# Four result tiles and eight block tiles, gate ahead of rank in the routing, and filler rows written by SyncE

## The diff under test

The result tiles go from two to four and the block tiles from six to eight; the new ones lie in `chunks`, which the expert stages don't use otherwise. In routing A, TensorE issues the gate of sequence i ahead of turning sequence i+1, and VectorE places sequence i-1 in the middle of the gate chain of sequence i. The six zero-row stores of each routing move from GpSimd (indirect, one address for each partition) to SyncE (one contiguous block at an address read into a register).

```diff
-        NXB = 6
-        xb = [fq[:, n * 2 * ROW:(n + 1) * 2 * ROW].rearrange("p (b r) -> p b r", b=2) for n in range(NXB)]
+        NXB, NACC = 8, 4
+        xb = [fq[:, n * 2 * ROW:(n + 1) * 2 * ROW].rearrange("p (b r) -> p b r", b=2) for n in range(6)]
...
+        acc += [chunks[:, 2 * n * D:2 * (n + 1) * D].rearrange("p (t n) -> p t n", t=2) for n in range(2)]
+        xb += [chunks[:, 4 * D + n * 2 * ROW:4 * D + (n + 1) * 2 * ROW].rearrange("p (b r) -> p b r", b=2) for n in range(2)]
...
+            def fill_up(k):
+
+                eng.wait_ge(sem[f"fill_placed_{k}"], at(f"fill_placed_{k}", 0))
+                for n in range(NPAIR):
+                    r = eng.value_load(fill_at[k][0:1, n:n + 1], min_val=0, max_val=NPAIR * CAPB - P)
+                    eng.dma_start(sorted_[bass.ds(r, P), :], fill[:, :]).then_inc(sem[f"filled_{k}"], 16)
+
             def load_unit(k, s):
                 n = FIRST[k] + s
                 eng.wait_ge(sem["b_turned"], at("b_turned", n - NXB))
-                eng.wait_ge(sem[f"token_stored_{n % 2}"], at(f"token_stored_{n % 2}", n // 2 - NXB // 2))
+                eng.wait_ge(sem[f"token_stored_{n % NACC}"], at(f"token_stored_{n % NACC}", (n - NXB) // NACC))
...
+            eng.wait_ge(sem["pool_setup"], NPOOL_FIRST)
+            fill_up("A")
             eng.wait_ge(sem["table_ready_A"], at("table_ready_A", 0))
...
+            fill_up("B")
             eng.wait_ge(sem["table_ready_B"], at("table_ready_B", 0))
...
             sort_rows("A", NSEQ - 1)
-            fill_up("A")
...
             sort_rows("B", NSEQ - 1)
-            fill_up("B")
...
-                    eng.wait_ge(sem[f"token_stored_{m % 2}"], at(f"token_stored_{m % 2}", m // 2 - 1))
+                    eng.wait_ge(sem[f"token_stored_{m % NACC}"], at(f"token_stored_{m % NACC}", m // NACC - 1))
...
-                eng.tensor_scalar(fill_at[k][:, :], end[:, :], number[:, 0:1], None, ALU.add).then_inc(sem[f"fill_placed_{k}"], 1)
+                eng.tensor_copy(fill_at[k][:, :], end[:, :]).then_inc(sem[f"fill_placed_{k}"], 1)
...
-                chain("A", i)
+                chain("A", i, (0, 1))
                 if i >= 1:
                     positions("A", i - 1, a0_rank(i - 1))
+                chain("A", i, (2, 3, 4))
...
             for i in range(NSEQ):
-                if i + 1 < NSEQ:
-                    a0_turn(i + 1)
                 eng.wait_ge(sem["x_high_A"], at("x_high_A", i))
                 eng.wait_ge(sem["gate_step_A"], at("gate_step_A", i - 2, 1))
                 gate(a0_gate(i), xg["A"][i % 2]).then_inc(sem["gate_ready_A"], 1)
+                if i + 1 < NSEQ:
+                    a0_turn(i + 1)
```

More of the change, by code:

```diff
@@ L82, in macaron_kernel @@
         ids = sb("ids", [P, NSEQ * T], i32)
-        number = sb("number", [P, 1])
         fill = sb("fill", [P, ROW])
@@ L147, in macaron_kernel @@
         fq = qsa[:, :].bitcast(fp32)
-        NXB = 6
-        xb = [fq[:, n * 2 * ROW:(n + 1) * 2 * ROW].rearrange("p (b r) -> p b r", b=2) for n in range(NXB)]
-        o_ = 2 * NXB * ROW
+        NXB, NACC = 8, 4
+        xb = [fq[:, n * 2 * ROW:(n + 1) * 2 * ROW].rearrange("p (b r) -> p b r", b=2) for n in range(6)]
+        o_ = 2 * 6 * ROW
         g1b, g2b, be2b = [fq[:, o_ + m * NEXP * D:o_ + (m + 1) * NEXP * D].rearrange("p (e n) -> p e n", e=NEXP)
@@ L215, in macaron_kernel @@
         for m in range(2):
+            mk(f"parts_stored_{m}", 32)
+        for m in range(NACC):
             mk(f"token_stored_{m}", 32)
-            mk(f"parts_stored_{m}", 32)
         for m in range(NXIN):
@@ L420, in macaron_kernel @@
         NPOOL_A0 = NPOOL_FIRST + 23
-        NPOOL = NPOOL_A0 + 24
+        NPOOL = NPOOL_A0 + 23
         NDVE_BIAS = 1
@@ L484, in _ @@
                 load_unit("A", s)
-            for n in (NU - 2, NU - 1):
-                eng.wait_ge(sem[f"token_stored_{n % 2}"], at(f"token_stored_{n % 2}", n // 2))
+            for n in range(NU - NACC, NU):
+                eng.wait_ge(sem[f"token_stored_{n % NACC}"], at(f"token_stored_{n % NACC}", n // NACC))
             def load_x1(i):
@@ L544, in _ @@
                 load_unit("B", s)
-            for n in (2 * NU - 2, 2 * NU - 1):
-                eng.wait_ge(sem[f"token_stored_{n % 2}"], at(f"token_stored_{n % 2}", n // 2))
+            for n in range(2 * NU - NACC, 2 * NU):
+                eng.wait_ge(sem[f"token_stored_{n % NACC}"], at(f"token_stored_{n % NACC}", n // NACC))
         @block.gpsimd
@@ L597, in sort_rows @@
                                            oob_is_err=False).then_inc(sem[f"rows_sorted_{k}{m}"], 16)
[L599 to L605, removed]
             def rest_of_setup():
@@ L628, in more_setup @@
                 step(eng.tensor_copy(count[:, :], counti[:, :]))
-                step(eng.tensor_copy(number[:, :], ids[:, 0:1]))
                 step(eng.memset(sums[:, :, :], 0.0))
@@ L699, in ffn @@
                     eng.wait_ge(sem["sum_first"], at("sum_first", m))
-                    eng.tensor_tensor(acc[m % 2], acc[m % 2], v[:, :, 1, :], ALU.add).then_inc(sem["summed"], 1)
+                    eng.tensor_tensor(acc[m % NACC], acc[m % NACC], v[:, :, 1, :], ALU.add).then_inc(sem["summed"], 1)
                 if 0 <= s - 2 < NU:
@@ L717, in ffn @@
                         eng.indirect_dma_start(by_token, bass.IndirectOffsetOnAxis(
-                            ap=xb[m % NXB][:, b, CI:CI + 1].bitcast(i32), axis=0), acc[m % 2][:, b, :], None,
-                            bounds_check=NTOK - 1, oob_is_err=False).then_inc(sem[f"token_stored_{m % 2}"], 16)
+                            ap=xb[m % NXB][:, b, CI:CI + 1].bitcast(i32), axis=0), acc[m % NACC][:, b, :], None,
+                            bounds_check=NTOK - 1, oob_is_err=False).then_inc(sem[f"token_stored_{m % NACC}"], 16)
             for s in range(NU + 3):
@@ L867, in ffn @@
                     m = n - 2
-                    eng.wait_ge(sem[f"token_stored_{m % 2}"], at(f"token_stored_{m % 2}", m // 2 - 1))
+                    eng.wait_ge(sem[f"token_stored_{m % NACC}"], at(f"token_stored_{m % NACC}", m // NACC - 1))
                     for b in range(2):
-                        ins = eng.activation(acc[m % 2][:, b, :], xb[m % NXB][:, b, 0:D], ACT.Identity,
+                        ins = eng.activation(acc[m % NACC][:, b, :], xb[m % NXB][:, b, 0:D], ACT.Identity,
                                              bias=xb[m % NXB][:, b, CM:CM + 1], scale=xb[m % NXB][:, b, CS:CS + 1])
@@ L1236, in ffn @@
                     eng.wait_ge(sem["z_scaled"], at("z_scaled", m))
-                    eng.tensor_tensor(acc[m % 2], acc[m % 2], v[:, :, 0, :], ALU.add).then_inc(sem["sum_first"], 1)
+                    eng.tensor_tensor(acc[m % NACC], acc[m % NACC], v[:, :, 0, :], ALU.add).then_inc(sem["sum_first"], 1)
                 if s < NU:
@@ L1253, in ffn @@
                             ins = eng.scalar_tensor_tensor(
-                                out=acc[m % 2][:, b:b + 1, :], in0=be2b[:, bass.ds(held[m][b][j], 1), :],
-                                scalar=xb[m % NXB][:, b, CW + j:CW + j + 1], in1=acc[m % 2][:, b:b + 1, :],
+                                out=acc[m % NACC][:, b:b + 1, :], in0=be2b[:, bass.ds(held[m][b][j], 1), :],
+                                scalar=xb[m % NXB][:, b, CW + j:CW + j + 1], in1=acc[m % NACC][:, b:b + 1, :],
                                 op0=ALU.mult, op1=ALU.add)
```

## What the kernel has to compute

```python
x = x + 0.5 * _L0_ffn_ref(_layernorm(x), gate_W, gate_b, W1, b1, g1, be1, W2, b2, g2, be2)
x = x + _L0_attn_ref(_layernorm(x), Wq, Wkv, Wo)          # 16 heads of 16, causal softmax
x = x + 0.5 * _L0_ffn_ref(_layernorm(x), ...)             # the same weights again

def _L0_ffn_ref(x, ...):
    gate_scores = xf @ gate_W + gate_b
    topk_scores, topk_idx = jax.lax.top_k(gate_scores, 2)
    weights = jax.nn.softmax(topk_scores, axis=-1)
    def expert(w1, bb1, gg1, bbe1, w2, bb2, gg2, bbe2):
        h = jax.nn.relu(_layernorm(xf @ w1 + bb1, gg1, bbe1))
        return _layernorm(h @ w2 + bb2, gg2, bbe2)
    ...
    return sum(weights * exp_out) + xf
```

## Baseline

| what | value |
|---|---|
| time, median of 3 runs | 1980.12 us (1970.88 to 1986.14) |
| profiled execution: time, span | 1984.36 us, 1982.6 us |
| busy share of the span: PE, DVE, ACT, POOL | 82%, 67%, 57%, 53% |
| chain that ended last: PE, issue, ACT, DVE, DMA, POOL | 45%, 12%, 11%, 10%, 10%, 9% |
| stores of results to their tokens on that chain | 7% |
| routing A, until the first unit's product | 0 to 219 us |
| expert stage A, then attention | from 219 us, from about 550 us |
| expert stage B, until the end | from 1633 us |

### Its profile

How to read it: one execution, slowest core, us unless ns; L and a number is a source line. 1 busy time by engine, 2 the same in 40 slices (tenths; PEclk the granted TensorE clock), 3 DMA queues, 4 the chain that set the end, 5 groups by cost and what they waited for, 6 DMA issues and landing times.

```text
span 1982.6 us, 44359 instructions
## 1 busy us (share of the span) xinstructions
PE 1618.1 (82%) x13288; PEld 1218.0 (61%) x13288; DVE 1334.3 (67%) x3549; ACT 1122.8 (57%) x2795; POOL 1058.0 (53%) x1722
## 2 busy tenths in 40 slices
PE   3354599999845999999999999998998729999995
PEld 3354588888833555555555555555554428889894
DVE  5755388878724666777776777776767336878784
ACT  2332267766532756666666666666665505666663
POOL 4766276776742434455544455543453344767675
PEclk9999999999966999999999999999999859999997
DMA  5232212122119755775655764556661121122120
GB/s 190 75 109 73 62 50 59 55 61 58 49 46 146 108 98 92 111 122 98 107 104 96 122 119 102 107 100 101 111 109 33 55 68 37 59 60 58 58 61 22
DMA packets 146496, 166.12 MB, mean 84 GB/s; under 512 B 16310, under 2 KB 136668, under 8 KB 146270
## 3 DMA queue, kind: packets, MB, share of 16 engines
q1 hardware_dynamic: 132046, 126.75, 33.3%
q0 software_dynamic: 13440, 35.72, 5.9%
q10 hardware_dynamic: 784, 0.81, 0.1%
HBM read 100.75 MB, written 63.25 MB: 83 GB/s over the span
## 4 chain that ended last, share of the span: by engine, by line
PE 45%; issue 12%; ACT 11%; DVE 10%; DMA 10%; POOL 9%; SPq 1%; POOLq 0%; DVEq 0%; ACTq 0%
PE bank L1384 10%; PE bank L1544 8%; DMA out_dram<-space,qsa 7%; PE bank L1528 6%; PE bank L1508 5%; PE bank L1572 5%; ACT space L907 4%; ACT space L849 4%; POOL rs L707 3%; DVE bm L1283 3%; PE bank L1391 3%; PE bank L1376 2%; PE bank L1510 2%; ACT space L870 1%; POOL out_dram L717 1%
## 5 line engine op out<-in xcount | busy, mean ns | idle before, releaser
L1283 DVE TENSOR_REDUCE bm<-bank 128x4 f32<-128x512 f32 x640 | 435.2, 687 | 245.5 <-PE bank L1510 241.7
L907 ACT ACTIVATE space<-bank 128x512 f32<-128x512 f32 x640 | 370.1, 595 | 312.6 <-PE bank L1544 199.4
L743 POOL TENSOR_SCALAR_AFFINE_SELECT space<-space 128x256 f32<-128x256 f32 x512 | 199.7, 408 | 446.6 <-ACT space L907 445.9
L1508 PE MATMUL bank<-ks,qsa 96*128 96x512 bf16 (+3 forms) x1024 | 278.6, 311 | 46.0 <-DVE bm L1283 28.6
L1528 PE MATMUL bank<-qsa,ks 99*128 99x512 bf16 (+3 forms) x1024 | 249.8, 306 | 58.4 <-ACT space L907 50.5
L849 ACT ACTIVATE space<-bank 128x256 bf16<-128x256 f32 x560 | 206.0, 378 | 91.7 <-PE bank L1457 82.6
L1384 PE MATMUL bank<-w_h,xtO_l 128*128 x1120 | 249.8, 307 | 8.3 <-DVE xtO_l L1264 8.3
L1508 PEld LDWEIGHTS bank<-ks,qsa 96*128 96x128 bf16 x1024 | 101.1, 99 | 200.4 <-DVE bm L1283 119.8
L1384 PEld LDWEIGHTS bank<-w_h,xtO_l 128*128 128x128 f32 x1120 | 200.7, 198 | 10.3 <-issue 10.2
L1510 PE MATMUL bank<-mask_q,identb 128*128 128x128 bf16 x1024 | 196.8, 224 | 0.0
L1544 PE MATMUL bank<-space,va 128*17 128x512 f32 (+3 forms) x2048 | 182.7, 453 | 1.4 <-POOL space L743 1.3
(11 more groups left out here) (252 smaller groups left out, 4404.0 us busy)
## 6 DMA issues: line engine op xcount, KB each, us to landing
scratch<-chunks SPq DMA_DIRECT2D x64, 384.0 KB, 2.5
qsa<-scratch SPq DMA_DIRECT2D x192, 128.0 KB, 4.5
ks<-scratch SPq DMA_DIRECT2D x192, 128.0 KB, 7.7
qsa<-sorted SPq DMA_DIRECT2D x140, 132.0 KB, 2.1
x<-out_dram SPq DMA_DIRECT2D x16, 512.0 KB, 5.0
res<-out_dram SPq DMA_DIRECT2D x16, 512.0 KB, 10.3
x<-in_L_attn_x_dram SPq DMA_DIRECT2D x6, 512.0 KB, 4.3
res<-in_L_attn_x_dram SPq DMA_DIRECT2D x5, 512.0 KB, 4.0
```

What stands on the lines that cost most here:

```text
L743: ins = eng.affine_select(out=v, in_=v, compare_op=ALU.is_ge, fill=0.0, base=0, pattern=[[0, 2], [1, P]], channel_multiplier=-1)
L907: eng.activation(dst, v, ACT.Exp, scale=SCALE).then_inc(sem["exp_ready"], 1)
L1283: eng.tensor_reduce(dst, src, AX.X, ALU.max).then_inc(sem["block_maxima"], 1)
L1508: eng.matmul(v[:, o:o + w_], qs[i % 2][0:KR, h, t * P:(t + 1) * P], ks[i % 2][0:KR, h, 0:w_], start=True, stop=False)
```

## A guess before measuring

Loops through a store's landing in the expert stages and GpSimd's norm in routing A, plus GpSimd's filler stores, were taken as the bound. Savings of 19, 14 and 13 us sum to 46: 1980 - 46 = 1934 us, 1914 to 1954.

## Timing with the edit

Change in run time: -3.6%.

The changed kernel takes 1907.31 us (three runs, 1906.72 to 1907.32) where the kernel before took 1980.12 us: a ratio of 0.9637, with a 95% interval of 0.9576 to 0.9697. That is 73 us faster; 46 us were forecast, and the time lies 7 us under the forecast range.

A forecast was written before the change was run, and what follows sets the result against it.

The forecast's parts named there:

- The filler rows: End of both routings: six stores moved to SyncE run beside the last sorting, 6.5 us saved in each stage, 13 us.
- TensorE is busy 95.69 of 100 us, so only its idle time can come back: Expert stages: four result tiles break the store loop but gain only TensorE's idle time, 0.38 us a step.
- cap of 27 us: Expert stages: the most that TensorE's idle time could give back over 70 steps.
- the 19 us: Expert stages: the saving counted out of at most 27 us, since filling and draining stay.
- the waits for loads: Expert stages: 8.5 us in 200, taken away by eight block tiles, counted as part of the same idle time.
- eight steady sequences save 1.7 us each: Routing A: gate ahead of turn leaves GpSimd the bound at about 8.1 us a sequence, 14 us saved.
- The way to lose: Expert steps: four engines' stages collide without the store's pacing, a step grows 0.9 us, 1998 us; slower by over 1%: 0.02.

## Review

### Why the direction was right and the size was not

The kernel became 73 us faster, 46 us were predicted. The main causes are two loops that the change opens, each with GpSimd's program order in it: in the expert stages the wait until stores of results have landed (32.6 us in the profile, 19 predicted), and in routing A TensorE's turn of the next sequence ahead of the gate of this one (26.7 us, 14 predicted). The filler rows gave 14.5 us, 13 predicted. All three mechanisms are as forecast; two sizes were wrong.

**The expert stages: the failed step is "TensorE is busy 95.69 of 100 us, so only its idle time can come back".** From it followed a cap of 27 us (0.38 us a step, 70 steps), of which the prediction counted 19. What came back was 32.6 us. TensorE was hardly on the path: between 1700 and 1800 us it has 11 us of the chain of the kernel before, and 99.8 of the changed one's. One round of that chain (start us, us, what):

```profile
1742.40 3.28 DMA out_dram<-space,qsa
...
1746.20 0.59 ACT space L870
1746.79 1.18 ACT space L849 x7
...
1748.33 0.19 POOL va L704
...
1748.60 1.12 POOL rs L707
...
1749.80 0.20 POOL zf L710
...
1750.54 0.34 POOL out_dram L717
1750.88 1.03 issue
1751.91 3.32 DMA out_dram<-space,qsa
...
1761.46 2.29 DMA out_dram<-space,qsa
```

A store lands, ScalarE may start the result tile two units on, its squares follow, GpSimd makes the norm's factor, and only then, in program order, issues the next store: 1751.91 - 1742.40 = 9.51 us without one matmul on the chain. A unit has 76 matmuls (48 products, 8 biases, 20 for turns). Between 1700 and 1800 us the kernel before ran 836 and the changed one 883, so a step is 100 us x 76 / 836 = 9.09 us before (the prediction had 8.86) and 100 x 76 / 883 = 8.61 us after. The difference, 0.48 us over 70 units, is 34 us; the two stages shrank by 18.4 + 14.2. Two profiles give this only roughly: the two stages together took 694 to 704 us in three kernels with two result tiles and six block tiles, and 668 to 672 us in three with four and eight, a gain of 23 to 36 us. So the stage times refute the 19 us and not the cap; the starts of the matmuls refute the cap.

The busy share told less than that, since a matmul's record lasts about 0.28 us while the next one starts 0.12 us after it: a stop of the stream shows as idle time only beyond the end of the last record. Of TensorE in the kernel before:

```profile
1749.05 0.28 PE L1384 MATMUL bank<-w_l,xtO_l 128*128 x1
1749.17 0.28 PE L1384 MATMUL bank<-w_h,xtO_l 128*128 x1
1749.29 0.28 PE L1457 MATMUL bank<-bias,rows_of 96*128 96x256 bf16 x1
1749.69 0.65 PE L1432 MATMUL bank<-identf,qsa 128*128 128x128 f32 x4
```

From 1749.29 to 1749.69 the next start is 0.28 us late, and only 0.12 us of it are idle in the records. Between 1700 and 1800 us seven such steps from start to start are over 0.25 us long and hold 6.3 us, 5.4 us more than at 0.12 us each, where the records leave 4.31 us idle. Of a step of 9.09 us that is 0.49 us, 34 us over 70 units. The changed kernel with two result tiles put back shows it best: 98.07 us busy out of 100, with only 843 matmuls. TensorE's own step could have been read from the kernel before, in the first units of stage B, where the chain is still TensorE's alone (window and its length, then busy us and instructions of TensorE, its weight loads, VectorE, ScalarE and GpSimd, then clock, DMA share and GB/s):

```profile
1650.00:1700.00 50.00, 50.00 (x448) 47.34 (x446) 39.48 (x86) 32.79 (x117) 30.62 (x40) 1.00 0.13 39
```

448 matmuls in 50 us are 8.48 us a unit, at the same granted clock of 1.00 (the upper level, 2.4 GHz): 0.6 us below the loop's 9.09, where the busy share promised 0.38. The changed kernel's 8.61 us doesn't quite reach it.

The Trainium skill warns of this: "Perfetto Trace Analysis", section "Identifying the Most-Contended Engine", says that the busy share of matmuls doesn't tell how far TensorE is from its limit, and names two better measures, the arithmetic done against the peak and the busy share of weight loads. The traces agree on the weight loads: they rose from 89.07 us of 100 in the kernel before to 94.54 us with the two deeper rings put into it alone, 6%, as the count of matmuls did (836 to 886).

**Which ring.** The prediction gave the gain to the result tiles, and took the waits for loads as part of the same idle time. That held: with two result tiles put back the changed kernel took 1932.7 us, 25 us more and 28.8 us in the two stages; with six block tiles put back it took 1911.9 us, 4.6 us more and 9.1 us in the stages, which is within the scatter between runs.

**Routing A: the failed step is "eight steady sequences save 1.7 us each", 14 us.** The rate was right within 0.2 us. From GpSimd's norm at 94 us on, a sequence took (153.22 - 94.34) / 6 = 9.81 us before and (152.38 - 94.61) / 7 = 8.25 us after. The count was wrong: the prediction gave the other sequences and the start nothing, without a reason. In the kernel before GpSimd still waited 5.9 us for places (the rows' addresses) at 187 us, ahead of the fourteenth sequence's rows (the last line is the changed kernel's):

```profile
94.34 1.05 POOL rstdA L571
...
153.22 1.05 POOL rstdA L571
...
187.14 0.97 POOL L595 DMA_INDIRECT sorted<-rowt,placeA  x1 [5.89 <-DVE placeA L1117]
...
152.38 1.04 POOL L583 TENSOR_TENSOR rstdA<-rvarA,neghalf 128x4 f32<-128x4 f32 x1
```

So the loop ran nearly to the end. The first sequence's first store came 4.5 us earlier (45.47 and 40.98 us) and the fourteenth's 26.5 us earlier (187.14 and 160.67): thirteen rounds at 1.7 us on average, and the start. The last two sequences saved nothing more; the last store came 26.7 us earlier. Put into the kernel before by itself, the order turned the first unit at 190.1 us in place of 216.5. TensorE's half of it does most of the work: with VectorE's half (the places of the sequence before, set into the middle of the gate's work) undone in the changed kernel the sequences kept 8.1 us each and the first turn came only 4.3 us later. VectorE's half by itself was not run. GpSimd was then the bound, as forecast: from 90 to 160 us of the changed kernel it has 54% of the chain, idle issue time 27%, a row store's landing 10% and TensorE 4%, where TensorE had 27% from 90 to 180 us before.

**The filler rows.** 6.5 us were predicted for each of two stages. Behind routing A's last row store the stage shrank by 7.4 us, and the gap between the last place of routing B and the first turn of stage B by 7.1 (20.5 to 13.5). Put into the kernel before by itself this part gave 8.3 and 7.3 us there and a ratio of 0.9909. What is left is a landing: with this part alone the last sorted row's (2.44 us), as forecast, but in the whole change that of SyncE's own last filler store (1.75 us), which the prediction didn't count on.

**The way to lose** was that the engines collide once the store no longer paces them. They don't: VectorE is busy about 85% and GpSimd 76% to 79% between 1700 and 1800 us, with the whole change and with the two rings alone put into the kernel before, and no wait for stores or loads is left among the five longest.

**What stays open.** The attention, which the change doesn't touch, was 3.4 us shorter in the profile after, and ranged from 1035 to 1047 us over the eight profiles. The expert stages were 10 us shorter with the filler rows alone than in the kernel before, though that part doesn't touch them. Nothing run here explains either; it is also why the sums of the medians and of the stages differ by some us.

### What to carry to other kernels

When a store's landing frees a buffer and the next store is issued behind work that needs that buffer, every round of the loop holds a landing and that work, 9.1 us here where TensorE needs 8.5 to 8.6; a deeper result ring opened it. Judge the room left on TensorE by counting its matmuls in equal windows, and against a stretch of the same trace where nothing holds it, not by its busy share. Before you count how many rounds a loop paces, look at the last rounds too: a wait at the very end says that it still ran.

### What the hardware showed

Stores of the same size (128 rows of 256 float32 values by indirect DMA) landed 2.29 to 3.32 us after issue in the rounds of the chain shown above, and 2.0 to 4.0 us over all 140 of the kernel before, so a loop through a landing has no fixed length; with two result tiles expert stage A took 345 to 352 us over four kernels, with four 333 to 339. The Trainium skill's fit in "DMA: Bandwidth & Descriptors", section "Anatomy of one DMA — SWDGE (gpsimd) path", of 2.0 us and the bytes at 436 GB/s gives an estimate of 2.3 us for these 131,072 bytes: the chain's shortest landing agrees, the longer ones it doesn't show.

SyncE's six filler stores are not cheaper than GpSimd's. In the kernel after they start at 169.68 to 176.12 us, 1.29 us apart with the reading of each address, and in the kernel before GpSimd's start at 202.89 to 209.28 us, 1.28 us apart. The gain is where they stand in the order, beside the last sorting in place of behind it, not what one costs.
